# A decoder layer on one core: the part ahead of the batch loop written out as one order per engine

## The chip, the cores and the metric

The kernel runs on 1 core of one Trainium2 chip. The metric is device time in microseconds (us): the kernel before takes 984.03 us, the median of 3 runs (983.46 to 984.42). The core's engines run side by side and meet only at semaphores: TensorE (PE) multiplies matrices into PSUM, VectorE (DVE), ScalarE (ACT) and GpSimd (POOL) do elementwise work, and SyncE (SP) issues the DMA transfers. Each engine runs its own instructions in order, so whatever waits holds up everything behind it on the same engine.

## The reference

A decoder layer on 32 sequences of 56 tokens with 128 channels: self-attention, cross-attention over 1500 context rows per sequence with 16 heads of 8 channels, and a mixture of experts, with a normalisation after each.

```
x = layernorm(x + self_attention(x))            # single head, softmax over the queries, upper triangle
q = x @ Wq + bq;  k = ctx @ Wk + bk;  v = ctx @ Wv + bv      # 16 heads of 8
x = layernorm(x + softmax(q k^T / sqrt(8)) v @ Wo + bo)      # 32 batches, 56 x 1500 scores per head
x = layernorm(x + experts(x))                   # 8 experts, top 2, at most 560 tokens each
```

## The kernel before, in words

The work has three parts. **Ahead of the loop**, self-attention is computed in four quads of 448 tokens (8 sequences each). For a quad: project, score, exponentials on ACT, mask and normalise on DVE, multiply with the values, add the residual and take the statistics (`first_attended`, `statistics`); GpSimd raises the variance to the power -0.5 (`first_power`); DVE makes the norm's additive term, minus mean times that power (`first_shifted`); ACT writes the normalised rows (`first_norm`); PE transposes them (`first_crossed`) and projects the queries (`first_query`); ACT copies these twice, in full and as a rounded high half (`query_copy`), and GpSimd subtracts to get the low half (`low_queries`). SP then moves the halves of the queries by DMA into the stacked buffer `Qs_all`.

**The loop** handles one batch per period of 12 slots: `for b in range(-2, 2)`, a counted loop, and a written-out end. In period b, PE makes the scores of batch b from the stacked keys `K_st[par]` and stacked queries `Q_st`, ACT takes exponentials, PE multiplies with the values. Meanwhile the keys and values of batch b+2 are projected, and batch b+1's row maxima are found: 21 matmuls called pieces, each 128x500 into one of two PSUM banks and each reduced by DVE (`reduce_max`); then one small reduction, a turn by PE (`max_transposed`), a negation into `max_row`, and 7 small DMAs that put the row into `Q_st`. The stacked keys of the next batch go by 12 DMAs out of `K_hi` and `K_lo`; `K_lo` is one buffer for all batches, so ACT may write the next batch's keys there only when the four DMAs out of it have landed (semaphores `klo0`, `klo1`). Periods -2 and -1 have no scores; their slots prepare batches 0 and 1, and the late quads of self-attention are dropped between them at fixed slots (`if b == -2: if c == 8: ...`). **After the loop** come the experts and the last norm.

Two buffers tie things together. The high and low halves of all queries, `Q_hi` and `Q_lo`, lie in the space of `K_st[1]`, so batch 1's stacked keys may be loaded, and its row of ones (partition 96 of `K_st`) set, only when the DMAs out of the halves have landed (semaphore `qr`). The rows of ones are set by GpSimd, 6000 elements on one partition each, one in period -2 and one in period 0.

SP's queue around period 0 is: the row of batch 0 (7 DMAs), the halves of quads 1 to 3 (12), the copy of the normalised rows to DRAM (1), a wait on `qr`, then batch 1's stacked keys, four from `K_lo` and eight from `K_hi`.

## Time and profile before

| what | value |
|---|---|
| median of 3 runs | 984.03 us |
| the profiled execution's own time | 987.25 us |
| its span | 985.5 us |
| PE, DVE, ACT, POOL busy | 936.4, 712.7, 649.8, 356.4 us |
| mean granted TensorE clock | 0.972 |
| first score matmul of batch 0 | 76.02 us into the span |

The span runs from the first to the last recorded instruction; the execution's time is 1.75 us longer. Times below are us from the start of the span. A row of the timeline merges neighbouring instructions of one kind; what stands in brackets is the idle time in front of it and what ended that.

### The profile page before, as it was taken

To read this page: it belongs to the slowest core of one execution; us is meant where nothing else is said; L and a number is where in the kernel's file an instruction comes from. 1 tells how busy PE (TensorE), PEld (TensorE's weight loads), DVE (VectorE), ACT (ScalarE), POOL (GpSimd) and SP (SyncE) were. 2 spreads that over 40 slices of the span, in tenths; PEclk is the share of its full clock that TensorE was granted. 3 is DMA by queue.
4 is the path that set the end of the run, shared out by engine and by line. 5 is a ranking of instruction groups with operands and counts; after the bars stand their busy time and mean duration, and the time that the engine had idled before them with its cause. 6 is when DMAs were issued, how large, how long until landed. Compare 5 with 4: busy or idle time off the path is not lost.

```text
span 985.5 us, 28920 instructions
## 1 busy us (share of the span) xinstructions
PE 936.4 (95%) x10535; PEld 758.5 (77%) x10535; DVE 712.7 (72%) x1425; ACT 649.8 (66%) x1081; POOL 356.4 (36%) x326
## 2 busy tenths in 40 slices
PE   7766999999999999999999999999999899999995
PEld 5535788778777878878777878878777678999895
DVE  4574777777777777777777777777788847777997
ACT  6444777777777777777777777777776444545554
POOL 4543363322233333222233333222331404112992
PEclk9678999999999999999999999999999989999998
DMA  5509655666665555666665555666654201002331
GB/s 140 122 24 217 142 119 120 144 139 138 137 140 121 117 117 121 141 140 139 137 140 118 117 117 121 143 139 138 137 120 95 66 1 44 23 22 70 142 113 41
DMA packets 42857, 111.44 MB, mean 113 GB/s; under 512 B 15491, under 2 KB 24901, under 8 KB 42693
## 3 DMA queue, kind: packets, MB, share of 16 engines
q1 hardware_dynamic: 42804, 110.77, 49.5%
q8 instruction: 30, 0.49, 0.2%
q14 instruction: 23, 0.18, 0.1%
HBM read 32.23 MB, written 1.89 MB: 35 GB/s over the span
## 4 chain that ended last, share of the span: by engine, by line
PE 89%; DVE 5%; ACT 2%; SPq 1%; DMA 1%; issue 1%; POOL 0%; ACTq 0%; DVEq 0%
PE psum L1480 18%; PE psum L1427 17%; PE psum L1551 13%; PE psum L1526 8%; PE psum L1535 8%; PE psum L1555 4%; PE psum L1595 3%; PE psum L1597 2%; PE psum L1596 2%; PE psum L1608 2%; PE psum L1607 2%; PE psum L1609 2%; PE psum L1436 1%; DVE arena L937 1%; PE psum L1539 1%
## 5 line engine op out<-in xcount | busy, mean ns | idle before, releaser
L937 DVE TENSOR_REDUCE arena<-psum 128x1 f32<-128x500 f32 x672 | 445.9, 672 | 197.2 <-PE psum L1427 196.8
L715 ACT ACTIVATE arena<-psum 125x896 f32<-125x896 f32 x384 | 348.3, 916 | 110.2 <-PE psum L1480 99.0
L1427 PE MATMUL psum<-K_hi,Q_bd 128*128 128x500 f32 x672 | 319.3, 484 | 4.8 <-DVE arena L937 4.4
L519 POOL TENSOR_TENSOR arena<-arena,K_hi 128x500 fp32r<-128x500 f32 x96 | 123.1, 1284 | 377.5 <-ACT K_hi L730 377.5
L1480 PEld LDWEIGHTS psum<-Q_st,K_st 97*125 97x125 f32 x1536 | 222.6, 190 | 30.2 <-issue 10.9
L1480 PE MATMUL psum<-Q_st,K_st 97*125 97x224 f32 x1536 | 243.8, 281 | 1.5 <-issue 0.8
L1551 PE MATMUL psum<-arena 125*25 125x168 f32 x3072 | 172.2, 314 | 0.1
L1427 PEld LDWEIGHTS psum<-K_hi,Q_bd 128*128 128x128 f32 x672 | 128.7, 192 | 52.7 <-issue 24.9
L783 ACT ACTIVATE K_st<-psum 128x448 fp32r<-128x448 f32 x128 | 69.8, 545 | 80.4 <-PE psum L1597 78.9
L1555 PE MATMUL psum<-arena 125*9 125x56 f32 x3072 | 118.3, 215 | 0.0
L1555 PEld LDWEIGHTS psum<-arena 125*9 125x9 f32 x3072 | 94.9, 92 | 17.2
L1526 PEld LDWEIGHTS psum<-WvA,arena 97*125 97x125 f32 x768 | 100.7, 190 | 3.8
L1535 PE MATMUL psum<-arena,WkA 97*128 97x500 f32 x186 | 95.1, 593 | 7.1 <-ACT arena L728 7.1
L1526 PE MATMUL psum<-WvA,arena 97*125 97x128 f32 x768 | 101.1, 275 | 0.0
L1551 PEld LDWEIGHTS psum<-arena 125*25 125x25 f32 x3072 | 69.7, 104 | 33.9 <-issue 27.9
L1030 DVE SCALAR_TENSOR_TENSOR K_st<-psum,K_st 128x448 fp32r<-128x448 f32 x128 | 77.1, 617 | 13.2 <-ACT K_st L783 12.4
L728 ACT COPY arena<-psum 128x500 f32<-128x500 f32 x93 | 53.8, 579 | 46.1 <-PE psum L1427 21.8
L549 POOL TENSOR_TENSOR Q_st<-arena,four_heads 96x896 fp32r<-96x896 f32 x32 | 53.7, 1678 | 55.7 <-PE psum L1480 55.6
L744 ACT COPY arena<-psum 125x384 f32<-125x384 f32 x96 | 46.7, 487 | 23.1 <-PE psum L1526 19.9
L730 ACT CAST K_hi<-arena 128x500 fp32r<-128x500 f32 x93 | 56.8, 611 | 3.0
L531 POOL TENSOR_TENSOR Q_bd<-Qt_all,head_rows 128x896 fp32r<-128x896 f32 x32 | 54.1, 1692 | 2.9 <-ACT Qt_all L657 2.4
L961 DVE RECIPROCAL arena<-psum 128x112 f32<-128x112 f32 x64 | 53.8, 844 | 1.4 <-PE psum L1436 1.4
(252 smaller groups left out, 1030.4 us busy)
## 6 DMA issues: line engine op xcount, KB each, us to landing
K_st<-K_hi SPq DMA_DIRECT2D x256, 187.5 KB, 4.7
K_st<-arena SPq DMA_DIRECT2D x128, 187.5 KB, 3.4
arena<-in_ctx SPq DMA_DIRECT2D x32, 562.5 KB, 6.8
arena<-gate_rows SPq DMA_DIRECT2D x8, 896.0 KB, 4.3
arena<-in_L_ffn_W SPq DMA_DIRECT2D x16, 256.0 KB, 3.2
Q_st<-max_row SPq DMA_DIRECT2D x224, 0.5 KB, 1.7
arena<-K_st SPq DMA_DIRECT2D x12, 168.0 KB, 4.0
x_rows<-x_all SPq DMA_DIRECT2D x1, 896.0 KB, 7.6
```

The lines of the kernel that those rows point to most:

```text
L519: g.tensor_tensor(low.bitcast(F32R), low, K_hi[:, par, n * KB:n * KB + KB].bitcast(F32), ALU.subtract).then_inc(F["keys_low"], 1)
L715: a.activation(P2[c % NP].rearrange("p (n k) -> p n k", n=2), psum[0:CK, 2 + 2 * (c % 2):4 + 2 * (c % 2), 0:HQ // 2], ACT.Exp)\
L730: a.copy(K_hi[:, par, n * KB:n * KB + KB], K_lo[:, n * KB:n * KB + KB]).then_inc(F["keys_high"], 1)
L783: a.activation(h_hi[u % 2][:, f], bank[f][:, 0:QC], ACT.Relu).then_inc(S4["hidden_high"], 1)
L937: v.reduce_max(mx[:, n // NB, n % NB:n % NB + 1], bank_of(n)[:, 0:KB], AX.X).then_inc(F["piece_max_taken"], 1)
L1030: v.scalar_tensor_tensor(h_lo[k % 2][:, f], bank[f][:, 0:QC], 0.0, h_hi[k % 2][:, f].bitcast(F32), ALU.max, ALU.subtract)\
L1427: mm(bank_of(n)[:, 0:KB], Q_bd[:, p].rearrange("p h q -> p (h q)")[:, 128 * (n // NB):128 * (n // NB) + 128], K_hi[:, p, (n % NB) * KB:(n ...
L1480: last = mm(bank[2 + 2 * (c % 2) + g // 2][0:CK, 4 * S * (g % 2):4 * S * (g % 2) + 4 * S], K_st[0:DC + 1, par, g, c * CK:c * CK + CK], Q_s ...
L1526: last = mm(bank[7][0:CK, 128 * k:128 * k + 128], ctxT2[:, (par + ahead) % 2, CK * q:CK * q + CK], WvA[:], start=True, stop=True)
L1535: mm(bank[7][:, 0:KB], WkA[:], ctxT2[:, par, n * KB:n * KB + KB], start=True, stop=True).then_inc(F["keys_made"], 1)
L1551: mm(bank[6][32 * m:32 * m + V3, 0:3 * S], values[:, k, V3 * m:V3 * m + V3], weights_[:, 3 * S * m:3 * S * m + 3 * S], start=(k == 0), sto ...
L1555: last = mm(bank[6][32 * m:32 * m + V1, 3 * S:4 * S], values[:, k, 4 * V3 + V1 * m:4 * V3 + V1 * m + V1], weights_[:, (12 + m) * S:(13 + m ...
```

## The change

Periods -2 and -1 are gone; what they did stands as one written order per engine ahead of a loop that begins at b = 0, built from the same helpers (`piece`, `value_project`, `key_project`, `turn`, `piece_max`, `row_max`, `row_out`, `key_copy`, `values_copy`, `spread_queries`, `stack_queries`, `load_keys`, `load_row`). The high and low halves of a quad's queries lie in that quad's own buffers, in place of its values and attention weights. DVE sets three quarters of `K_st[0]`'s row of ones as its first instruction, GpSimd the rest and all of `K_st[1]`'s at the end of its constants. GpSimd makes the additive term of the norm (`shift`), ahead of the loop and in the last norm; DVE gives it minus the mean (`minus`). The products of `xWo` with the permutation move behind the last query.

```diff
-            for b in range(-2, 2):
-                period(b, b % 2, b // 2)
+            for b in range(2):
+                period(b, b, 0)
...
-        Q_hi, Q_lo = [K_st[:, 1].rearrange("p g k -> p (g k)")[:, a:a + B * S] for a in (0, B * S)]
+        def query_half(n, o):
+            place, base_ = (arena[:], start) if n == 0 else (outputs_place, (n - 1) * FIRST_WORDS)
+            return place[:, base_ + o:base_ + o + QC]
...
+            sp.wait_ge(F["keys_high"], NB + PRIME)
+            load_keys(0, (0, 1))
+            sp.wait_ge(F["keys_low"], NB + PRIME)
+            load_keys(0, (2,))
+            sp.wait_ge(S1["queries_split"], 1)
...
+            sp.wait_ge(F["max_row_ready"], 1 + PRIME)
+            load_row(0)
+            sp.wait_ge(S1["queries_split"], NQ)
...
-                    if isinstance(b, int) and b == 0:
-                        sp.wait_ge(D_["qr"], 16 * 3 * HG)
...
+            step(g.memset(K_st[DC:DC + 1, 0, HG - 1].bitcast(F32), 1.0))
+            step(g.memset(K_st[DC:DC + 1, 1].rearrange("p g k -> p (g k)").bitcast(F32), 1.0))
...
+            def shift(S_, base, n):
+                pool.wait_ge(S_["rstd_ready"], n + 1 + base)
+                g.tensor_tensor(quads3[n].shift, quads3[n].minus, quads3[n].rstd, ALU.mult).then_inc(S_["shift_ready"], 1)
...
-                    pool.wait_ge(D_["qr"], 16 * 3 * HG)
-                    pool.wait_ge(F["queries_spread"], 3 + PRIME)
-                    step(g.memset(K_st[DC:DC + 1, 1].rearrange("p g k -> p (g k)").bitcast(F32), 1.0))
...
             crossed_copy(1)
-            act.wait_ge(F["ones_ready"], 1 + PRIME)
+            act.wait_ge(D_["klo0"], 16 * HG)
+            key_copy(1, 1, 0, bank[7])
+            first_norm(2)
...
+                if shifts:
+                    v.tensor_scalar(q.minus, q.mv[:, :, 0], -1.0, None, ALU.mult)
...
-            def first_shifted(n):
-
-                dve.wait_ge(S1["rstd_ready"], n + 1)
-                v.scalar_tensor_tensor(quads3[n].shift, quads3[n].mv[:, :, 0], -1.0, quads3[n].rstd, ALU.mult, ALU.mult).then_inc(S1["shift_ready"], 1)
...
+            v.memset(K_st[DC:DC + 1, 0, 0:HG - 1].rearrange("p g k -> p (g k)").bitcast(F32), 1.0).then_inc(F["ones_ready"], 1)
...
+            for n in range(8):
+                piece_max(0, n)
+            first_attended(3)
+            for n in range(8, PIECES):
+                piece_max(0, n)
+            row_max(0)
+            row_out(0)
```

Line numbers change with the edit: the code around L1427 (pieces) is L1414 after it, L1526 is L1421, L1535 is L1426, L937 is L946, L645 is L669, L657 is L681.

On ACT, before, from the last value copy ahead of batch 0's keys to quad 0's queries (L664/L666 copy a third of the keys and round it, L639 copies attention weights, L627 values, L645 writes the norm, L651 copies its transpose, L657/L659 copy and round the queries):

```order
L633 ACTIVATE OS_all,arena<-OS_all,arena 112x112 x4
L664 COPY arena<-psum 128x500
L666 CAST K_hi<-arena 128x500
L664 COPY arena<-psum 128x500
L666 CAST K_hi<-arena 128x500
L664 COPY arena<-psum 128x500
L666 CAST K_hi<-arena 128x500
L639 COPY OS_all<-psum 112x448
L645 ACTIVATE x_all<-arena 112x128 x4
L627 COPY OS_all<-psum 112x512
L651 COPY arena<-psum 128x448
L657 ACTIVATE Qt_all<-psum,bq_col 128x448
```

The same stretch now, from the last exponentials to quad 0's queries:

```order
L657 ACTIVATE OS_all,arena<-OS_all,arena 112x112 x4
L651 COPY OS_all<-psum 112x512
L688 COPY arena<-psum 128x500
L690 CAST K_hi<-arena 128x500
L651 COPY OS_all<-psum 112x512
L669 ACTIVATE x_all<-arena 112x128 x4
L663 COPY OS_all<-psum 112x448
L675 COPY arena<-psum 128x448
L688 COPY arena<-psum 128x500
L690 CAST K_hi<-arena 128x500
L681 ACTIVATE Qt_all<-psum,bq_col 128x448
```

One third of batch 0's keys now stands ahead of the last exponentials, one behind them, and one behind quad 0's norm.

On GpSimd, before, from quad 0's power to batch 0's stacked queries (L508 is the power, L519 a low half of keys, L531 spreads the queries of one batch for the pieces, L513 a low half of queries, L549 stacks the queries):

```order
L508 TENSOR_TENSOR arena<-arena,minus_half 112x4
L519 TENSOR_TENSOR arena<-arena,K_hi 128x500 x3
L508 TENSOR_TENSOR arena<-arena,minus_half 112x4
L531 TENSOR_TENSOR Q_bd<-Qt_all,head_rows 128x896
L513 TENSOR_TENSOR K_st<-Qt_all,K_st 128x448
L536 MEMSET K_st 1x6000
L508 TENSOR_TENSOR arena<-arena,minus_half 112x4
```

The same stretch now:

```order
L522 TENSOR_TENSOR arena<-arena,minus_half 112x4
L526 TENSOR_TENSOR arena<-arena 112x4
L547 TENSOR_TENSOR arena<-arena,K_hi 128x500 x3
L522 TENSOR_TENSOR arena<-arena,minus_half 112x4
L526 TENSOR_TENSOR arena<-arena 112x4
L535 TENSOR_TENSOR Q_bd<-Qt_all,head_rows 128x896
L531 TENSOR_TENSOR arena<-Qt_all,arena 128x448
L522 TENSOR_TENSOR arena<-arena,minus_half 112x4
L526 TENSOR_TENSOR arena<-arena 112x4
```

Each power is followed by the additive term (L526), and the row of ones is gone from between the quads.

On SP, now, from batch 0's stacked keys to batch 1's (L378 issues the row, L395 the halves of quads 1 to 3, L396 the copy to DRAM); before, the four from `arena`, which is `K_lo`, stood ahead of the eight from `K_hi`, and the last two rows waited on `qr`:

```order
L372 DMA K_st<-K_hi 32x1500 x8
L372 DMA K_st<-arena 32x1500 x4
L386 DMA arena<-arena 32x448 x12
L352 DMA arena<-in_ctx 96x1500
L378 DMA Q_st<-max_row 1x16x8 x7
L395 DMA arena<-OS_all 32x3x448 x12
L396 DMA x_rows<-x_all 112x2048
L372 DMA K_st<-arena 32x1500 x4
L372 DMA K_st<-K_hi 32x1500 x8
```

## Rows read from the trace of the kernel before

**Rows 1.** Windows: us, busy us of PE, PEld, DVE, ACT, POOL (instructions), clock, DMA share, GB/s.

```profile
24.00:36.00 12.00, 5.86 (x23) 4.58 (x23) 5.95 (x15) 5.55 (x12) 6.95 (x7) 0.59 0.60 134
...
76.00:107.60 31.60, 24.39 (x294) 18.90 (x294) 14.03 (x23) 16.25 (x26) 13.83 (x7) 0.89 0.83 194
...
160.60:187.00 26.40, 26.40 (x332) 20.71 (x320) 19.14 (x35) 20.15 (x32) 9.11 (x7) 1.00 0.61 133
```

**Rows 2.** Timeline of SP: start us, us, issuing line, times.

```profile
70.26 4.32 SPq L390 DMA_DIRECT2D Q_st<-max_row  x7
74.63 7.58 SPq L367 DMA_DIRECT2D arena<-K_st  x12
82.25 0.59 SPq L395 DMA_DIRECT2D x_rows<-x_all  x1
86.46 3.18 SPq L378 DMA_DIRECT2D K_st<-arena  x4
```

**Rows 3.** The chain that ended last, 81 to 87 us.

```profile
81.61 4.77 DMA arena<-K_st
```

**Rows 4.** Timeline of ACT.

```profile
21.42 0.57 ACT L664 COPY arena<-psum 128x500 f32<-128x500 f32 x1
22.02 0.61 ACT L666 CAST K_hi<-arena 128x500 fp32r<-128x500 f32 x1
...
27.81 1.65 ACT L645 ACTIVATE x_all<-arena 112x128 f32<-112x128 f32 x4 [2.52 <-DVE arena L875]
...
92.72 0.58 ACT L728 COPY arena<-psum 128x500 f32<-128x500 f32 x1 [9.84 <-DMA K_st<-arena]
```

**Rows 5.** Timeline of PE.

```profile
31.14 1.86 PE L1366 MATMUL psum<-arena,xWq_sb 128*128 128x448 f32 x2 [0.62 <-ACT arena L651]
...
36.42 0.77 PE L1427 MATMUL psum<-K_hi,Q_bd 128*128 128x500 f32 x1
...
76.02 0.67 PE L1480 MATMUL psum<-Q_st,K_st 97*125 97x224 f32 x4 [0.83 <-issue]
...
93.35 2.04 PE L1535 MATMUL psum<-arena,WkA 97*128 97x500 f32 x2 [7.08 <-ACT arena L728]
```

**Rows 6.** Timeline of POOL.

```profile
10.55 0.66 POOL L478 COPY four_heads<-head_rows 32x4 f32<-32x4 f32 x3
...
22.78 1.39 POOL L508 TENSOR_TENSOR arena<-arena,minus_half 112x4 f32<-112x4 f32 x1 [11.12 <-DVE arena L838]
24.14 3.62 POOL L519 TENSOR_TENSOR arena<-arena,K_hi 128x500 fp32r<-128x500 f32 x3
...
33.82 1.69 POOL L531 TENSOR_TENSOR Q_bd<-Qt_all,head_rows 128x896 fp32r<-128x896 f32 x1 [2.38 <-ACT Qt_all L657]
...
36.66 5.09 POOL L536 MEMSET K_st<- 1x6000 f32 x1
```

**Rows 7.** Timeline of DVE.

```profile
20.03 1.13 DVE L867 SCALAR_TENSOR_TENSOR arena<-psum,arena 112x128 f32<-112x128 f32 x4
...
24.28 3.50 DVE L875 SCALAR_TENSOR_TENSOR arena<-arena 112x4 f32<-112x4 f32 x1 [0.91 <-POOL arena L508]
...
70.70 3.88 DVE L937 TENSOR_REDUCE arena<-psum 128x1 f32<-128x500 f32 x6 [0.47 <-PE psum L1427]
...
767.51 1.11 DVE L843 TENSOR_SCALAR x_all<-x_all,arena 112x128 f32<-112x128 f32 x4
...
774.61 4.52 DVE L843 TENSOR_SCALAR x_all<-x_all,arena 112x128 f32<-112x128 f32 x4
```

**Rows 8.** Windows of 2 us after PE stopped (columns as in rows 1).

```profile
88.00:90.00 2.00, 0.00 (x0) 0.00 (x0) 0.00 (x0) 0.00 (x0) 2.00 (x1) 1.00 0.84 199
90.00:92.00 2.00, 0.00 (x0) 0.00 (x0) 0.00 (x0) 0.00 (x0) 1.92 (x2) 0.76 0.94 222
```

**Rows 9.** Timeline of ACT and POOL in the last norm.

```profile
977.11 5.18 ACT L814 ACTIVATE x_all<-psum,arena 112x128 f32<-112x128 f32 x14 [6.27 <-DVE arena L1212]
...
980.06 1.01 POOL L561 TENSOR_TENSOR arena<-arena,minus_half 112x4 f32<-112x4 f32 x1 [0.48 <-DVE arena L838]
```

More of the change, by code:

```diff
@@ L1382, in _ @@
             first_scores(3)
[L1383 to L1394 removed]
+            first_attend(0)
@@ L1406, in _ @@
+            mm(bank[6][:, 128:256], perm[:, SLOTS - 1, :], w_sb["xWo"][:], start=True, stop=True)
             for s in range(SLOTS - 1):
-                last = mm(bank[7][:, 256 + s:257 + s], perm[:, s, :], ones[:, 0:1], start=True, stop=True)
+                last = mm(bank[6][:, 256 + s:257 + s], perm[:, s, :], ones[:, 0:1], start=True, stop=True)
             last.then_inc(w_ps, 1)
-            pe.wait_ge(S1["weights_copied"], NQ)
-            pe.wait_ge(consts, 3)
+            pieces1(2, 3)
@@ L1523, in period @@
                             pe.wait_ge(F["values_copied"], b * NB + (ahead * NB + n) + PRIME)
-                        for k in range(4):
-                            q = 4 * n + k
-                            last = mm(bank[7][0:CK, 128 * k:128 * k + 128], ctxT2[:, (par + ahead) % 2, CK * q:CK * q + CK], WvA[:], start=True, stop=True)
-                        last.then_inc(F["values_made"], 1)
-                    if c in K_SLOTS and has(b, 2) and not (isinstance(b, int) and b == -2):
+                        value_project((par + ahead) % 2, n)
+                    if c in K_SLOTS and has(b, 2):
                         n = K_SLOTS.index(c)
```

458 lines of the change are left out of this document (251 added, 207 removed).

## The prediction

> **What bounds the kernel now.** I read the page first, then windows by stage, the chain of waits over the first 110 us, and the timeline of each engine there. The loop is full: a period of 26.4 us has PE busy for 26.40 us at clock 1.00 [rows 1], and the change leaves the loop's content alone. What is thin is the beginning. From 24 to 36 us PE is busy for 5.86 of 12 us at clock 0.59; and period 0, the first with scores, takes 31.60 us with PE busy for 24.39 [rows 1]. So the question is how much sooner the work up to the end of period 0 gets done.
>
> Three waits make up the thin part. First, quad 0: its additive term takes DVE 3.50 us for four elements per partition, from 24.28 to 27.78, exactly until GpSimd's three low halves of keys (24.14 to 27.76) are through [rows 6, 7]; ACT's norm starts at 27.81 [rows 4]. Second, the 21 pieces of batch 0: the first at 36.42, the row only at 70.26, because the pieces are dealt out over slots, and batch 0's scores follow at 76.02, 5.8 us behind the row's first DMA [rows 2, 5]. Third, a stop inside period 0: ACT waits 9.84 us to write keys over K_lo, until 92.72, for batch 1's four DMAs out of it, and PE 7.08 us behind it until 93.35 [rows 4, 5]. Those four are issued at 86.46, behind 12 DMAs (74.63) and one large copy (82.25), after a wait of 3.6 us in which the twelve land (the last was issued at 81.61 and took 4.77) [rows 2, 3].
>
> The trace thus names the moment from which everything later is shifted one for one: ACT's write at 92.72. It lies 22.46 us behind the row's first DMA at 70.26. I need two numbers: when the row is ready in the new order, and how long the new queue takes from there.
>
> **When the row is ready.** I walked the new order of each engine with the durations of the rows. Up to quad 0's statistics, scores come ahead of the values on PE and a weight copy ahead of a value copy on ACT; that brings the statistics forward by 1.4 us, to 21.3 (before: 20.03, four residual adds in 1.13, then 1.5 of statistics [rows 7]). My step here: an add plus statistics is 2.65 us. The power takes 1.39 and is ready at 22.7 [rows 6].
>
> The additive term on GpSimd: no row has such a multiplication. From above it is the power on the same shape, 1.01 to 1.39 us; from below the 32x4 copies, 0.66/3 = 0.22 [rows 6, 9]. I take 0.25, as the multiplication computes nothing like a power. In quad 0 either end is covered: ACT is not there yet. It ends the last exponentials at 21.9 and has a value copy (0.57, the size of a key copy), a key copy with its rounding (1.11 as overlapped) and a value copy ahead, so the norm runs from 24.2 to 25.9 (1.65) [rows 4]. Transposes at the slow clock 1.0, a copy 0.55, the query product 1.86 and its copy (0.6, like a key copy) lead to 30.1 [rows 4, 5]. But GpSimd has the third low half of keys in front of the spread: ACT makes that key only after quad 0's norm, by 28.7; then 1.2 for the low half, 1.0 power, 0.25 term, and the spread from 31.2 to 32.9 (1.69) [rows 6]. PE is then in a value projection at the slow clock until 33.7, and DVE in quad 2's adds and statistics from 32.05 to 34.7. So the first reduction starts at 34.7, where before it was a little behind 36.42.
>
> From there DVE has 21 reductions of 0.65 (3.88/6) and one add with statistics: 13.6 + 2.65 = 16.3 us, to 51.0 if nothing else waited [rows 7]. It will: 1.3 us at pieces 1 and 2, where quad 1's transposes stand between; then ACT becomes the late one. From 42.9 it has, in this order and each waiting for the last: transposed rows 0.55, key 1.2, norm 1.65, key 1.2, queries 1.2, rows 0.55, norm 1.65, key 1.2, queries 1.2, rows 0.55, together 10.95, and 2.2 us of waits for PE between, so 56.05. PE makes the last query product (0.9), one piece (0.4) and the turn (0.4), DVE the negation (0.3): row ready at 58.05 us. Against 70.26 that is 12.2 us earlier. I hold this number to 2.5 us either way.
>
> **From the row to ACT's write.** The row 4.37, twelve halves 7.62 and the copy 0.6 put the first of the four DMAs at 70.65 [rows 2]. The wait of 3.6 us is gone from SP. What is late next is the transfers themselves: after PE stopped, the DMA engines were 84 to 94% busy [rows 8] with just this backlog. From below: ACT's write 6.26 us after the first issue, as before (86.46 to 92.72), gives 76.9. From above: the same backlog at the same pace, 22.46 us behind the row, gives 80.5. The idle share in 6 us, some 0.08, is worth 0.5 us. I take 80.0, the upper end less that, because the rows show the engines nearly full. ACT writes then, 12.7 us earlier than at 92.72.
>
> The Trainium skill, DMA: Bandwidth & Descriptors, section Queues, rings and completion order, says that each DMA engine takes descriptors in the order of its ring, so the four cannot pass the large copy in front of them. By that rule the upper end holds, by latency alone the lower; the rows at 84 to 94% lean to the rule.
>
> Does PE get there in time? After the turn it has nine pieces of batch 1, two value projections and the xWo products; DVE's pace of 0.65 and its copies bring it to 66.8. Up to its stop it needed 10.2 us from 76.02 (its last matmul ended at 86.3), so it arrives at 77.0 and waits 3.5 us instead of 7.08 [rows 5]. PE has slack: the row is what counts.
>
> **The clock.** Before, PE's clock read 1.00 at 88 to 90 us and 0.76 at 90 to 92, PE having done nothing since 86.3 [rows 8]; that is a fall to the lower level (1.2 GHz) during the wait, and the first product after it took 2.04 us for two passes, where a warm one takes half. A stop of 3.5 us ends before the point at which this one fell. What that saves lies between 0 (ACT begins its backlog of exponentials only at 92.72 and may be the slower one anyway) and 2.0 (the first product 1.0, and four smaller groups behind it some 0.25 each); I take 1.2, by the product, which PE alone makes.
>
> **Smaller parts.** The rows of ones: GpSimd's two of 5.09 us leave the middle, and 7500 elements at 0.85 ns each (5.09/6000) take 6.4 us from 11.7 on; its wait of 11.12 us ahead of 22.78 shows the room [rows 6]. DVE's 4500 elements at its start: no row; at the same pace 3.8 us, done before 5.5 us when DVE is first needed; 0, or +0.3 at worst. The last norm: ACT's 14 pieces run without a break from 977.11 to 982.29 [rows 9]. They can now start at 974.5, but the last two still wait for the power of 980.06 to 981.07 and then a term of 0.25: end 982.2, gain 0. With a term of 1.0 us each, four terms and powers in a row on GpSimd end it 1.7 us later.
>
> **The sum.** -12.7 (row and queue) - 1.2 (clock) + 0 (last norm) = -13.9 us. The profiled execution would go from a span of 985.5 and a time of 987.25 to 971.6 and 973.35. The median of the runs lies 3.2 us below the profiled execution, so 984.03 - 13.9 = 970.1 us.
>
> **The rivals.**
> - Late row, 0.28. DVE and GpSimd get in each other's way again. For: four adds of 1.11 us took 4.52 at 774.61, scalar operations on SBUF, like the new `minus` and the variance's epsilon, and they lay beside GpSimd's products [rows 7]. The statistics of quad 2 can now end while GpSimd does spread and low half (1.69 + 1.1 us), and those of quad 3 beside another spread (1.69). Together the row is 4.5 us later, gain 9.4, time 974.6. Against: by my walk GpSimd is idle at 34.4, but by only 0.4 us.
>   The Trainium skill, SBUF — State Buffer, section Who interferes with whom, has this as a rule: VectorE instructions with two SBUF inputs, or in a two-port mode such as `tensor_scalar`, and GpSimd instructions lock each other out for a whole instruction. By that rule removing L875 helps and adding `minus` is exposed in the same way; the 3.50 and 4.52 us agree.
> - Early keys, 0.17. The four DMAs land by latency at 76.9, and PE's arrival at 77.0 becomes the bound. Gain 15.8 + 1.2 = 17.0, time 967.0. Against: [rows 8].
> - Long terms in the last norm, 0.05: 1.7 us back, 971.8.
> - Slower than before, 0.03. ACT now waits for klo0 (batch 0's four DMAs out of K_lo) ahead of batch 1's first key, and behind that wait stand norms 2 and 3 and all the queries that the row needs. SP issues those four last, after eight others; by my walk they are issued by 37.0, land at about 40.5, and ACT comes at 43.9. Every us beyond 43.9 is one in the total. It turns the sign only from a landing at 57.8, 17 us late; at 60 us it would be 986.
> - No change, 0.02: a new wait in period 0 or 1 eats all of it, 984.
>
> The forecast itself, with the row at 56 to 60 us and the keys behind the copy, has 0.45. Its own range is 967.5 to 972.5. With the late row at up to 974.6 and early keys to 966, the range is 965.5 to 974.8. A measurement of this kernel tells about 0.2% (2 us) from no change: faster 0.95, same 0.02, slower 0.03.
>
> **What would show it.** Right: no DVE operation of several us ahead of the pieces; norm 0 on ACT at about 24.2; the row's first DMA near 58; the four K_lo DMAs issued right behind the copy at about 70.6 with no gap, and landing near 80; ACT's write there; PE's wait about 3.5 us at clock 1.00 afterwards; then every period shifted by the same 14 us and as long as before; the last ACT group ending as far from the end as now. Wrong: the row near 54 or 62; landing near 77; or a loop period of another length, which nothing here accounts for.

## The result, and the profile after

The changed kernel takes 980.11 us (median of 10 runs, 976.82 to 983.06) beside 983.88 us for the kernel before (10 runs). The ratio is 0.9957, with a 95% interval of 0.9939 to 0.9975: it is faster, by 0.43% or 4.2 us. Forecast were 970.1 us and a gain of 13.9. The sign held; the time lies outside the range.

Its profiled execution has a span of 981.2 us (before 985.5) and a time of 982.91. The page's totals:

```profile
PE 934.3 (95%) x10535; PEld 753.6 (77%) x10535; DVE 737.5 (75%) x1426; ACT 647.0 (66%) x1081; POOL 350.3 (36%) x334
```

PE has nearly the work that it had (936.4 us before), but DVE has 25 us more (712.7 before) for one instruction more (1426 after 1425). That is the first hint: something makes DVE's instructions longer.

**The beginning.** DVE before, where it turns the sign of quad 1's maxima, four elements per partition (L853, which is L885 now):

```profile
14.56 0.17 DVE L853 TENSOR_SCALAR arena<-arena 112x4 f32<-112x4 f32 x1
```

DVE after, at the same work, and at the end of quad 0's statistics (L870):

```profile
14.52 3.66 DVE L885 TENSOR_SCALAR arena<-arena 112x4 f32<-112x4 f32 x1
14.70 3.49 DVE L890 TENSOR_TENSOR arena<-arena,causal 112x448 f32<-112x448 f32 x1
15.24 2.94 DVE L891 RECIPROCAL arena<-arena 112x4 f32<-112x4 f32 x1
...
25.13 0.17 DVE L869 TENSOR_SCALAR arena<-arena 112x4 f32<-112x4 f32 x1
25.20 0.16 DVE L870 TENSOR_SCALAR arena<-arena 112x4 f32<-112x4 f32 x1
```

And GpSimd's beside it, with PE's wait:

```profile
13.06 5.09 POOL L495 MEMSET K_st<- 1x6000 f32 x1
25.52 1.26 POOL L522 TENSOR_TENSOR arena<-arena,minus_half 112x4 f32<-112x4 f32 x1 [7.37 <-DVE arena L870]
26.86 0.20 POOL L526 TENSOR_TENSOR arena<-arena 112x4 f32<-112x4 f32 x1
```

```profile
18.35 0.97 PE L1366 MATMUL psum<-ident,arena 112*112 112x112 f32 x4 [3.63 <-DVE arena L890]
```

The stall of 3.50 us at L875 is gone; GpSimd's new term takes 0.20 us. But a new stall of 3.66 us stands ten microseconds earlier, at the sign of quad 1's maxima, and all three rows end at 18.18, when GpSimd's memset of the row of ones ends (18.15). The same operation of quad 0 took 0.84 us instead of 0.17, from 12.19 to 13.03, where GpSimd's first memset (1500 elements, 11.66 to 13.00) ends. Quad 0's statistics end at 25.36 instead of at the forecast 21.3.

**From the row to period 0.** SP, then ACT and PE; they answer to [rows 2, 4, 5]:

```profile
62.10 5.31 SPq L378 DMA_DIRECT2D Q_st<-max_row  x7
67.46 7.80 SPq L395 DMA_DIRECT2D arena<-OS_all  x12
75.30 0.59 SPq L396 DMA_DIRECT2D x_rows<-x_all  x1
75.94 4.74 SPq L372 DMA_DIRECT2D K_st<-arena  x4
```

```profile
86.83 0.58 ACT L688 COPY arena<-psum 128x500 f32<-128x500 f32 x1 [9.92 <-DMA K_st<-arena]
```

```profile
87.46 2.04 PE L1426 MATMUL psum<-arena,WkA 97*128 97x500 f32 x2 [7.17 <-ACT arena L688]
```

The windows of the wait (columns as in [rows 1]; the clock is the third number from the end):

```profile
80.00:82.00 2.00, 0.28 (x2) 0.00 (x0) 0.99 (x2) 0.00 (x0) 0.00 (x0) 1.00 1.06 362
82.00:84.00 2.00, 0.00 (x0) 0.00 (x0) 0.00 (x0) 0.00 (x0) 0.00 (x0) 0.55 0.99 195
84.00:86.00 2.00, 0.00 (x0) 0.00 (x0) 0.00 (x0) 0.00 (x0) 0.00 (x0) 0.50 1.05 231
```

The row comes 8.16 us earlier and ACT's write of the keys 5.89 us earlier. PE's wait is as long as before (7.17 after 7.08) and the clock falls in it again. The chain of waits in this stretch, by line, says what lies between the row and the keys:

```profile
by line: SPq L395 24.4%; DMA K_st<-arena 23.1%; SPq L378 16.8%; SPq L372 12.3%; PE psum L1426 6.8%; issue 4.1%; PE psum L1401 3.4%; PE psum L1414 2.1%; SPq L396 2.0%; ACT arena L688 1.9%; ACT OS_all L675 1.5%; PE psum L1431 1.1%; DVE max_ro
```

SP issues 7 + 12 + 1 DMAs without a gap, about 0.7 us each, and behind them the four out of `K_lo` take 10.9 us from the first issue to ACT's write, on DMA engines that read 0.99 to 1.06 busy.

**The loop and the end.** The sums of the attention weights mark the loop's first and last full period. Before, then after:

```profile
L1436 PE MATMUL psum<-arena,sum_rows x64: 350/351/457, 108.3 to 798.4; 128*128 128x224 f32 x64
```

```profile
L1545 PE MATMUL psum<-arena,sum_rows x64: 350/351/457, 102.6 to 794.0; 128*128 128x224 f32 x64
```

5.7 us are gained at the first sum and 4.4 at the last. A period takes 22.15 us before and 22.26 after; what differs in it is DVE's scaling of the outputs. GpSimd's low keys and this scaling start within 0.15 us of each other. Before, DVE comes first:

```profile
227.21 0.38 DVE L964 SCALAR_TENSOR_TENSOR OS_all<-arena 128x224 f32 x1
...
271.50 0.38 DVE L964 SCALAR_TENSOR_TENSOR OS_all<-arena 128x224 f32 x1
```

```profile
227.35 1.36 POOL L519 TENSOR_TENSOR arena<-arena,K_hi 128x500 fp32r<-128x500 f32 x1 [10.18 <-ACT K_hi L730]
```

After, GpSimd does:

```profile
222.08 1.38 DVE L1018 SCALAR_TENSOR_TENSOR OS_all<-arena 128x224 f32 x1
...
266.59 1.38 DVE L1018 SCALAR_TENSOR_TENSOR OS_all<-arena 128x224 f32 x1
```

```profile
221.96 1.25 POOL L547 TENSOR_TENSOR arena<-arena,K_hi 128x500 fp32r<-128x500 f32 x1 [9.98 <-ACT K_hi L690]
```

Two periods take 44.29 us before and 44.51 after. The groups of the counted loop say that this is so all the way (busy, mean ns of one), before and after:

```profile
L964 DVE SCALAR_TENSOR_TENSOR OS_all<-arena 128x224 f32 x26 | 9.9, 382 | 0.0
```

```profile
L1018 DVE SCALAR_TENSOR_TENSOR OS_all<-arena 128x224 f32 x26 | 36.0, 1385 | 0.0
```

26 us more for the same 26 instructions: that is DVE's longer busy time. Most of it disappears in DVE's idle time; 0.11 us per period doesn't. (That the scaling causes these 0.11 us is shown by e7 below.)

The last norm, which [rows 9] showed to be one uninterrupted group, now starts sooner and ends no sooner, as forecast:

```profile
969.06 1.50 ACT L844 ACTIVATE x_all<-psum,arena 112x128 f32<-112x128 f32 x4 [3.55 <-POOL arena L526]
973.14 3.77 ACT L844 ACTIVATE x_all<-psum,arena 112x128 f32<-112x128 f32 x10 [2.57 <-POOL arena L526]
```

From the last sum to the end of the span it is 187.1 us before and 187.2 after.

**The account of the two profiled executions.** +5.7 at the first sum. -2.65 from there to the scaling at 670.29 before and 667.24 after (561.99 us before, 564.64 after: the longer periods). +1.3 over the loop's last periods (128.1 and 126.8 us: the clock, see the end of this document). -0.1 behind the loop. Together 4.3, the difference of the spans.

### The profile page after: what moved, and what is told of

Same layout as the page of the kernel before. It is cut to its first block, busy times and chain, and to the rows that moved or that the text cites. A ratio compares the mean times of both kernels' runs of the same rounds, so it can differ in the third digit from the quotient of the medians.

```text
span 981.2 us, 28874 instructions
## 1 busy us (share of the span) xinstructions
PE 934.3 (95%) x10535; PEld 753.6 (77%) x10535; DVE 737.5 (75%) x1426; ACT 647.0 (66%) x1081; POOL 350.3 (36%) x334
## 4 chain that ended last, share of the span: by engine, by line
PE 90%; DVE 4%; ACT 2%; SPq 2%; issue 1%; DMA 1%; POOL 0%; ACTq 0%; DVEq 0%
PE psum L1590 18%; PE psum L1414 18%; PE psum L1655 13%; PE psum L1421 8%; PE psum L1426 8%; PE psum L1659 4%; PE psum L1682 3%; PE psum L1683 2%; PE psum L1684 2%; PE psum L1695 2%; PE psum L1694 2%; PE psum L1696 2%; PE psum L1545 1%; PE psum L1431 1%; SPq L395 1%
## 5 line engine op out<-in xcount | busy, mean ns | idle before, releaser
L946 DVE TENSOR_REDUCE arena<-psum 128x1 f32<-128x500 f32 x672 | 443.0, 671 | 176.9 <-PE psum L1414 176.7
L1414 PE MATMUL psum<-K_hi,Q_bd 128*128 128x500 f32 x672 | 310.0, 470 | 7.0 <-DVE arena L946 4.2
L547 POOL TENSOR_TENSOR arena<-arena,K_hi 128x500 fp32r<-128x500 f32 x96 | 119.9, 1249 | 407.3 <-ACT K_hi L690 407.3
L1414 PEld LDWEIGHTS psum<-K_hi,Q_bd 128*128 128x128 f32 x672 | 128.2, 191 | 64.9 <-issue 27.1
L1426 PE MATMUL psum<-arena,WkA 97*128 97x500 f32 x192 | 99.0, 597 | 7.3 <-ACT arena L688 7.2
L1421 PEld LDWEIGHTS psum<-WvA,arena 97*125 97x125 f32 x768 | 99.8, 189 | 3.8
L1421 PE MATMUL psum<-WvA,arena 97*125 97x128 f32 x768 | 100.4, 274 | 0.0
L1655 PEld LDWEIGHTS psum<-arena 125*25 125x25 f32 x3072 | 69.5, 104 | 34.1 <-issue 32.9
```

The lines of the kernel that those rows point to most:

```text
L547: g.tensor_tensor(low.bitcast(F32R), low, K_hi[:, par, n * KB:n * KB + KB].bitcast(F32), ALU.subtract).then_inc(F["keys_low"], 1)
L946: v.reduce_max(mx[:, n // NB, n % NB:n % NB + 1], bank_of(n)[:, 0:KB], AX.X).then_inc(F["piece_max_taken"], 1)
L1414: mm(bank_of(n)[:, 0:KB], Q_bd[:, par].rearrange("p h q -> p (h q)")[:, 128 * (n // NB):128 * (n // NB) + 128], K_hi[:, par, (n % NB) * KB ...
L1421: last = mm(bank[7][0:CK, 128 * k:128 * k + 128], ctxT2[:, par, CK * q:CK * q + CK], WvA[:], start=True, stop=True)
L1426: mm(into[:, 0:KB], WkA[:], ctxT2[:, par, n * KB:n * KB + KB], start=True, stop=True).then_inc(F["keys_made"], 1)
L1655: mm(bank[6][32 * m:32 * m + V3, 0:3 * S], values[:, k, V3 * m:V3 * m + V3], weights_[:, 3 * S * m:3 * S * m + 3 * S], start=(k == 0), sto ...
```

## The experiments

All are compared with the kernel before on the same chip. Positions (us into the span) of each profiled execution:

| run | row's first DMA | key write by ACT | first sum | last sum | span | median | ratio to before |
|---|---|---|---|---|---|---|---|
| before | 70.26 | 92.72 | 108.3 | 798.4 | 985.5 | 983.88 | |
| changed | 62.10 | 86.83 | 102.6 | 794.0 | 981.2 | 980.11 | 0.9957 |
| e0 changed, again | 60.24 | 84.51 | 100.3 | 787.6 | 974.9 | 978.50 | 0.9956 |
| e1 ones later | 56.91 | 81.14 | 97.0 | 788.6 | 975.6 | 976.89 | 0.9901 |
| e3 sign with two inputs | 55.17 | 79.46 | 94.9 | 783.7 | 972.8 | 974.54 | 0.9904 |
| e4 term on DVE again | 63.28 | 87.53 | 105.2 | 795.4 | 982.5 | 984.12 | 0.9990 |
| e9 before + ones at time 0 | 74.96 | 98.31 | 113.4 | 799.2 | 985.8 | 988.79 | 1.0056 |
| e7 scaling earlier | 60.03 | 84.38 | 100.0 | 787.8 | 975.1 | 976.88 | 0.9929 |
| e2 keys first | 60.43 | no wait | 99.0 | 787.9 | 975.4 | 980.49 | 0.9955 |
| e6 halves behind row 1 | 61.90 | no wait | 92.6 | 791.5 | 980.5 | 980.07 | 0.9957 |
| e12 copy later | 61.50 | 84.36 | 100.9 | 789.2 | 976.3 | 980.42 | 0.9953 |
| e10 halves split | 61.74 | no wait | 92.4 | 788.9 | 976.3 | 977.08 | 0.9912 |
| e8 three edits | 56.44 | no wait | 88.5 | 784.8 | 971.9 | 973.43 | 0.9887 |
| e11 three edits, split | 55.30 | no wait | 88.4 | 780.4 | 969.6 | 966.51 | 0.9808 |

The key write is that of batch 1's first slot; where it did not wait, the stop lies later. Single executions of one kernel differ by up to almost 10 us, mostly by the clock at the end of the loop; so gains are read from the ratios, and what an edit does from the positions.

**e0, the changed kernel again.** 

> The changed kernel once more, unchanged, so that the others have a neighbour on the same chip. If the gain is what the first comparison says: ratio 0.9957, 4.2 us under the kernel before. If who comes first in the loop (GpSimd's low parts, 0.12 us ahead of VectorE's scaling) is settled by the program and not by chance, VectorE's scaling takes 1.38 us in most periods again (0.38 in the kernel before), and the time between the first and the last sum is 691.4 us, against 690.2. If it is chance, some of this is gone.

Measured: ratio 0.9956 (0.9931 to 0.9982), and the scaling takes 1.38 us again in 26 of 26. Who comes first in the loop is settled by the program: it was so in all seven other runs that keep the changed kernel's loop (1382 to 1387 ns in each of e1 to e4, e6, e10 and e12), and in e9, which keeps the loop of the kernel before, DVE came first (382 ns). The time from the first to the last sum was 687.3 us, not 691.4: 4.1 us less with periods just as long. So there is a third thing in the loop that varies from one execution to the next.

**e1, the rows of ones later.** 

> One edit: GpSimd's two memsets of ones (1.34 and 5.09 us) stand behind the second spread of queries, in GpSimd's 7.95 us of idle time ahead of the norm of quad 3. Theory A (the memset of 1x6000 holds VectorE's small tensor_scalar and what is behind it for 3.66 us, at a place where all wait for it): the negation of quad 1 takes 0.17 us instead of 3.66, quad 0's statistics end at 21.4 instead of 25.36, the first reduction of piece maxima starts at 34.7 instead of 38.63, the row's first DMA at 58.1 instead of 62.10, and the end comes 4 us earlier: 976.1 by the changed kernel's 980.1, ratio to before 0.992. Rival B (what comes after is bound by the transfers or by the loop, so that the 4 us are lost behind): the row's DMA at 58.1, yet ScalarE's write of the keys stays near 86.8 or the first sum near 102.6, ratio 0.9957. Rival C (the small operations are late for another reason, such as code loading or the wait for the scores): the negation still takes over 3 us, row at 62.1.

```diff
-            step(g.memset(K_st[DC:DC + 1, 0, HG - 1].bitcast(F32), 1.0))
-            step(g.memset(K_st[DC:DC + 1, 1].rearrange("p g k -> p (g k)").bitcast(F32), 1.0))
...
             spread_queries(1, 1)
+            pool.wait_ge(F["queries_spread"], 2 + PRIME)
+            step(g.memset(K_st[DC:DC + 1, 0, HG - 1].bitcast(F32), 1.0))
+            step(g.memset(K_st[DC:DC + 1, 1].rearrange("p g k -> p (g k)").bitcast(F32), 1.0))
```

DVE in this run, quad 1's sign and mask:

```profile
15.22 0.17 DVE L886 TENSOR_SCALAR arena<-arena 112x4 f32<-112x4 f32 x1
15.29 0.62 DVE L891 TENSOR_TENSOR arena<-arena,causal 112x448 f32<-112x448 f32 x1
```

The memset moved to 38.50, beside DVE's reductions and residual adds, which read PSUM or two inputs and did not stretch (0.63 us for each reduction). The row's first DMA came at 56.91, 3.3 us ahead of the repeat and 5.2 ahead of the first profile; everything up to the first sum moved by 3.3 to 5.7. Ratio 0.9901 (0.9869 to 0.9933), as theory A had it at 0.992. B and C fall: the 4 us were not absorbed behind, and the cause was the memset.

**e3, the memset left, the operation changed.** 

> One edit: the sign of the maxima is turned by a scalar_tensor_tensor with both inputs in SBUF, -2 x + x, instead of a tensor_scalar with one; the memsets of ones stay at time 0. Theory A (GpSimd's memset shuts out what VectorE reads over both of its ways into SBUF from one tensor, and not an operation that reads two): the turned sign of quad 1 takes 0.17 us beside the 5.09 us memset instead of 3.66, the causal mask (two inputs) behind it 0.6 instead of 3.49, and the reciprocal behind that (one input) is still held to the memset's end at 18.15. ScalarE's exponentials of quad 1 start up to 3.5 us earlier; the end moves by 0 to -3.5 us, as the reciprocal is waited for or not. Rival B (the memset shuts out every operation of VectorE): all three still end at 18.15, ratio 0.9957. Rival C (not the memset at all): the three are late however they are written.

```diff
-                v.tensor_scalar(quads3[n].nm, quads3[n].nm, -1.0, None, ALU.mult)
+                v.scalar_tensor_tensor(quads3[n].nm, quads3[n].nm, -2.0, quads3[n].nm, ALU.mult, ALU.add)
```

GpSimd, then DVE, in this run:

```profile
13.07 5.09 POOL L495 MEMSET K_st<- 1x6000 f32 x1
```

```profile
13.95 0.16 DVE L885 SCALAR_TENSOR_TENSOR arena<-arena 112x4 f32<-112x4 f32 x1
14.03 0.62 DVE L890 TENSOR_TENSOR arena<-arena,causal 112x448 f32<-112x448 f32 x1
14.57 0.17 DVE L891 RECIPROCAL arena<-arena 112x4 f32<-112x4 f32 x1
```

The memset runs from 13.07 to 18.16 as before, and none of the three waits. So it is not the memset as such, and not DVE as such, but the pair of this memset and a `tensor_scalar`. The two engines meet not only at semaphores, then: an instruction that waits for no semaphore can be held by an instruction of the other engine. Expected was that the reciprocal would still be held; it was not. In the first profile the mask and the reciprocal only stood behind the sign. The ratio is 0.9904 (0.9871 to 0.9936), the same as in e1, by another way. Rivals B and C fall.

The Trainium skill, SBUF — State Buffer, section Who interferes with whom, says that VectorE with two SBUF inputs contends with a GpSimd instruction that reads SBUF and not with one that only writes it, while `tensor_scalar` in a two-port mode contends with any. By that rule the traces agree: a memset reads nothing, and the two-input form passes it in 0.16 us where `tensor_scalar` took 3.66; beside GpSimd's low keys, which read, the two-input scaling took 1.38 us instead of 0.38.

**e9, this part alone on the kernel before.** 

> One part of the change alone, on the kernel before: GpSimd's 5.09 us memset of batch 0's row of ones is moved from 36.66 us to right behind the constants (about 11.7 to 16.8 us). Theory A (there it holds VectorE's small tensor_scalar and reciprocal, and all behind them, for up to 4 us, while at 36.66 it delayed only low parts and a norm's power): statistics of quad 0 are 2 to 4 us later, and the end comes 0 to 4 us later, ratio 1.000 to 1.004; a VectorE operation between 12 and 17 us takes over 2 us. Rival B (the memset costs nothing there): no such operation, and the end is up to 2 us earlier as the queries' low parts of quad 1 come 5 us sooner, ratio 0.998 to 1.000.

```diff
-                    step(g.memset(K_st[DC:DC + 1, 0].rearrange("p g k -> p (g k)").bitcast(F32), 1.0))
...
+            step(g.memset(K_st[DC:DC + 1, 0].rearrange("p g k -> p (g k)").bitcast(F32), 1.0))
             def later_constants():
```

GpSimd, then DVE, in this run:

```profile
11.82 5.09 POOL L482 MEMSET K_st<- 1x6000 f32 x1 [0.15 <-POOL sum_rows L451]
```

```profile
12.84 4.10 DVE L854 TENSOR_SCALAR arena<-arena 112x4 f32<-112x4 f32 x1
13.74 3.20 DVE L850 SCALAR_TENSOR_TENSOR OS_all<-psum,other_batch 112x448 f32<-112x448 f32 x1
17.00 0.62 DVE L853 TENSOR_REDUCE arena<-OS_all 112x4 f32<-112x448 f32 x1
```

The same stall in the other kernel: 4.10 us to the memset's end at 16.91, the row 4.7 us later, ratio 1.0056 (1.0035 to 1.0077). Theory A, slightly more than it allowed. Moving a row of ones to idle time, costed at nothing, alone makes the kernel slower.

**e4, the norm's term on DVE again.** 

> One part of the change undone: the additive term of the first norm (mean times reciprocal deviation, with its sign) is made by VectorE again with one scalar_tensor_tensor of two SBUF inputs, the rest of the first part stays. Theory A (beside GpSimd's low keys such an operation waits, as the one of 3.50 us in the kernel before did): the term of quad 0 takes over 1 us and up to 3.6, the first norm starts 1 to 3.5 us later than at 27.1, VectorE's work behind it too, the row is 1 to 4 us later than 62.1, and the end 1 to 4 us later: 981 to 984, ratio 0.997 to 1.000. Rival B (the term's place is off the path here): ratio 0.9957.

```diff
-                shift(S1, 0, n)
...
+            def first_shifted(n):
+                dve.wait_ge(S1["rstd_ready"], n + 1)
+                v.scalar_tensor_tensor(quads3[n].shift, quads3[n].mv[:, :, 0], -1.0, quads3[n].rstd, ALU.mult, ALU.mult).then_inc(S1["shift_ready"], 1)
```

DVE in this run:

```profile
28.41 0.93 DVE L906 SCALAR_TENSOR_TENSOR arena<-arena 112x4 f32<-112x4 f32 x1
```

The row comes at 63.28 and the median is 984.12, ratio 0.9990 (0.9971 to 1.0010), theory A. The stretched operation itself is a small part (0.93 us, under the expected range): the statistics of quads 1, 2 and 3 come 1.3, 2.6 and 3.1 us later than in e0 as well. How the rest divides between the wait for the power and what stands behind it was not separated.

**e2, e6, e12, e10: where the transfers stand.** These four change only SP's order. 

> One edit: SP's 12 DMAs of batch 1's stacked keys stand right behind the 7 of the row, ahead of the 12 of the query halves and the copy of the scratch. Theory A (ScalarE's write of the keys, and so TensorE's stop of 7.17 us, hangs on the 12 large DMAs that stand ahead, 9 us of full DMA engines): ScalarE's write comes at 86.83 - 8.5 = 78.4, TensorE's stop at 80.28 to 87.46 is gone, the clock stays up for 1.2 us more, and the end comes 7 to 8.4 us earlier: 972.5, ratio 0.989. Rival B (the keys' own landing, 10.9 us after their issue, and the row's packets set it): ScalarE's write at 84 to 86, gain 1 to 3 us, ratio 0.993 to 0.995. Rival C (the halves, now late, hold the stacked queries of batch 1): the stop only moves behind period 0, ratio 0.9957.

```diff
             load_row(0)
+            sp.wait_ge(F["keys_low"], 2 * NB + PRIME)
+            load_keys(1, (2, 0, 1))
             sp.wait_ge(S1["queries_split"], NQ)
```

PE in this run:

```profile
97.56 1.15 PE L1592 MATMUL psum<-Q_st,K_st 97*125 97x224 f32 x4 [6.93 <-issue]
```

The stop at 80 us is gone and one of 6.93 us stands at 90.6, ahead of batch 1's first scores, which need the second row; its DMAs were issued at 84.14, behind the halves and the copy. (GpSimd waited for the halves too, 3.64 us, but its stacked queries were ready at 91.3, and the keys had been issued by 74.0; so the row is the likely one of the three. The profile names no releaser for this wait, and no run separates them.) The ratio is 0.9955: no gain, the outcome of rival C, with the row in the place of the stacked queries.

> One edit to the changed kernel: SP's 12 DMAs of the query halves of quads 1 to 3 and the copy of the scratch stand behind the row of batch 1, at the end of period 0, and not ahead of its keys. Theory A (about 9 us of full DMA engines lie between the first row and the first scores of batch 1, and whatever stands last in them is what TensorE waits for: the keys in the changed kernel, the second row in the run with the keys first, which stopped TensorE for 6.93 us at 90.6 instead of at 80.3): with the halves behind both, neither is waited for, TensorE's stop of 7.17 us and its slow clock behind it are gone or under 2 us, and the first sum of the attention loop stands at 102.6 - 7 - 1.5 = 94, the end at 972 (ratio 0.987 to 0.989). Rival B (the second row lands late whatever stands ahead of it, since 7 DMAs of one partition each take 13.4 us from the first issue to the last landing): the stop stays at 5 us or more, ratio 0.9957. Rival C (the halves, now 20 us later, hold GpSimd's stacked queries of batch 2 or the scaling of batch 0): the stop comes back one period later, ratio 0.9957.

```diff
-            sp.wait_ge(S1["queries_split"], NQ)
...
-            sp.dma_start(x1_rows, x1_all[:]).then_inc(x1_saved, 16)
...
                     load_row(1 - par)
+                if isinstance(b, int) and b == 0:
+                    later_halves()
```

ACT in this run:

```profile
107.76 0.58 ACT L692 COPY arena<-psum 128x500 f32<-128x500 f32 x1 [9.03 <-DMA K_st<-arena]
```

The first sum does come at 92.6, 10 us sooner than in the changed kernel, better than theory A asked for. Then PE stops for 6.27 us at 102, behind ACT's wait for batch 2's keys, and the gain is given back: ratio 0.9957 (0.9943 to 0.9970). That is rival C's outcome, the stop one period later, but through another buffer than it named. A took it that nobody waits for what stands behind the halves, and `K_lo` is one buffer for all batches, so in each period ACT waits for the four DMAs issued next. The windows of this run show what a better order has to fill:

```profile
84.00:88.00 4.00, 4.00 (x70) 3.50 (x60) 2.55 (x6) 3.40 (x7) 2.90 (x2) 1.00 0.03 5
...
96.00:100.00 4.00, 4.00 (x34) 3.00 (x36) 2.53 (x5) 2.45 (x4) 0.00 (x0) 1.00 1.09 204
```

A DMA share of 0.03 at 84 to 88, and full engines at 96 to 100.

> One edit to the changed kernel: the copy of the scratch (0.92 MB) stands behind the row of period 1 instead of ahead of batch 1's keys. Theory A (the wait of ScalarE's key write is a debt of transfers): the wait shrinks by the copy's time at full engines, about 2.6 to 3 us, from 9.92 to 7, TensorE's stop from 7.17 to 4.3, and the end comes 2.7 us earlier plus up to 1 us of clock: 977, ratio 0.9925. Rival B (the copy's large packets lie on queues beside the small ones and cost them nothing): the stop stays at 7 us, ratio 0.9957.

```diff
-            sp.dma_start(x1_rows, x1_all[:]).then_inc(x1_saved, 16)
...
+                if isinstance(b, int) and b == 1:
+                    sp.dma_start(x1_rows, x1_all[:]).then_inc(x1_saved, 16)
```

ACT's wait fell from 9.92 to 8.05 us and PE's stop from 7.17 to 5.30, so 1.9 us of 2.7 expected; beside e0, where they were 9.47 and 6.71, it is 1.4. From the row to the key write it is 22.9 us instead of 24.7 (24.3 in e0). The ratio, 0.9953 (0.9931 to 0.9975), tells no gain. A is right on the mechanism; on the time the run is inconclusive, as 1.4 to 1.9 us are inside the interval.

> One edit to the changed kernel, to SP's order alone: batch 1's keys right behind the first row, then 4 of the 12 DMAs of the query halves, the second row, the other 8, and the copy of the scratch a period later. Theory A (between the first row and period 1 the DMA engines have more to carry than the time leaves them, so wherever the 2.06 MB of halves and the 0.92 MB of the copy stand together, what is behind them stops TensorE once, for 6.3 to 7.2 us: keys 1, row 1 or keys 2; in the run with the halves behind the second row the engines then stood nearly idle from 80 to 91 us): a third of the halves moves into that idle time and the copy out of the way, so the debt of about 7 us falls by 3.4 + 2.6 us, the stop is 0 to 2 us long, the clock stays up, and the end is 6 to 8 us earlier than the changed kernel's: 973, ratio 0.989. Rival B (each such stop has its own cause, a landing time of 10 us for small DMAs): a stop of 6 us or more stays somewhere between 75 and 125 us, ratio 0.9957.

```diff
             load_row(0)
+            load_keys(1, (2, 0, 1))
+            later_halves((0,))
...
+                if isinstance(b, int) and b == 0:
+                    later_halves((1, 2))
+                if isinstance(b, int) and b == 1:
+                    sp.dma_start(x1_rows, x1_all[:]).then_inc(x1_saved, 16)
```

ACT, then PE in this run:

```profile
102.87 0.58 ACT L697 COPY arena<-psum 128x500 f32<-128x500 f32 x1 [4.33 <-DMA K_st<-arena]
```

```profile
103.50 1.10 PE L1435 MATMUL psum<-arena,WkA 97*128 97x500 f32 x2 [1.57 <-ACT arena L697]
```

One stop of 1.57 us is left. Ratio 0.9912 (0.9882 to 0.9942): about 4 us under the changed kernel, half of what A expected. B falls: the small DMAs have no landing time of their own that forces such a stop. What A overstated is the clock. In the windows behind this stop PE is busy all the time, and the granted clock (third number from the end) reads 0.56 and 0.59:

```profile
104.00:108.00 4.00, 4.00 (x13) 2.71 (x12) 1.53 (x3) 3.60 (x6) 2.35 (x2) 0.56 1.03 202
108.00:112.00 4.00, 4.00 (x54) 2.54 (x53) 0.86 (x2) 2.10 (x3) 1.57 (x4) 0.59 0.60 130
```

An estimate from windows of 2 us, PE's busy time times what its clock lacked of 1.00: 3.4 us were lost behind this stop of 1.57 us, and 2.5 us behind the changed kernel's of 7.17. The low level costs no less behind the short stop than behind the long one.

**e7, the scaling earlier in the loop.** 

> One edit to the changed kernel, in the loop: VectorE's scaling of the outputs stands two reductions earlier, so that it doesn't start 0.11 us behind GpSimd's low keys. Theory A (GpSimd's low keys and VectorE's two-input scaling shut each other out; in the kernel before VectorE came first and took 0.38 us, in the changed one GpSimd did and the scaling took 1.38, which makes two periods 44.52 us instead of 44.29): the scaling takes 0.38 us in every period, two periods take 44.29 us or less, and the end comes 28 x 0.115 = 3.2 us earlier, ratio 0.9925. Rival B (the reductions moved behind the scaling are late for TensorE, which writes the next pieces): two periods stay at 44.5, ratio 0.9957. Rival C (the longer period has another cause, as in TensorE's own order): the scaling takes 0.38 and the periods stay.

```diff
                     taken(b, c, EARLY_PIECES)
+                    if c == 5 and has(b, -1):
+                        dve.wait_ge(F["sums_inverted"], 2 * b + PRIME)
...
                     taken(b, c, MID_PIECES)
```

DVE, then GpSimd, in this run:

```profile
216.80 0.38 DVE L1005 SCALAR_TENSOR_TENSOR OS_all<-arena 128x224 f32 x1
...
261.16 0.38 DVE L1005 SCALAR_TENSOR_TENSOR OS_all<-arena 128x224 f32 x1
```

```profile
218.78 1.26 POOL L547 TENSOR_TENSOR arena<-arena,K_hi 128x500 fp32r<-128x500 f32 x1 [9.94 <-ACT K_hi L690]
```

The two are 2 us apart, and the scaling takes 0.38 us in the counted loop. Measured over 23 periods, from the third sum of the weights to the 26th, a period takes 22.17 us here, 22.16 in the kernel before and in e9, and 22.26 to 22.28 in the changed kernel and the eight runs that keep its loop. Ratio 0.9929 (0.9916 to 0.9943); theory A said 0.9925. (In the table the time from the first to the last sum is no shorter here than in e0, because the loop's last periods, which vary by the clock, took 3 us more.) So the changed kernel lost some 3 us in its loop, whose instructions were the same and in the same order: only their timing against each other had moved, by a quarter of a microsecond. Why the loop of the kernel before settled with DVE first was not tried. A later or an earlier start of the loop is not enough: e9's first sum is 5 us later than before and DVE stays first, and with first sums from 92.4 to 105.2 us GpSimd stays first in all eight runs.

**e8 and e11, the edits together.** 

> Three edits to the changed kernel together: the turned sign with two inputs, the halves behind the second row, the scaling two reductions earlier. If the three costs are separate, their gains add: 5 + 8 + 3.2 = 16 us under the changed kernel, 964 by its 980.1, ratio 0.979. If the first two share a bound (the transfers), less than 13 of it comes: 967 to 970. If the earlier scaling brings nothing: 967.

> Three edits to the changed kernel together: the turned sign with two inputs, SP's order with the halves split and the copy a period later, and the scaling two reductions earlier in the loop. If the three are separate costs, the gains add: 5 + 7 + 3.2 = 15 us under the changed kernel, 965, ratio 0.980. If the transfers only move their stop again, it is the 973.4 of the earlier run with three edits, ratio 0.9887.

e8 (sign of e3, SP's order of e6, scaling of e7) reached 973.43 us, ratio 0.9887 (0.9870 to 0.9905): within its interval what the changed kernel's 0.9957 becomes with the gains of e3 and e7 (0.9876), with nothing from e6, as e6 alone says. e11 (the same with e10's order) reached 966.51 us, ratio 0.9808 (0.9781 to 0.9836), or about 19 us under the kernel before and 13.6 under the changed one; 965 was expected. Taken off 0.9957, the gains that e3, e7 and e10 show by themselves give 0.9831, which lies in this interval: the three costs are separate and add up.

## Why the prediction was wrong

**The mechanisms that held.** L875's stall is gone and the term on GpSimd costs 0.20 us (forecast 0.25). SP goes through without its wait. PE arrives at its stop at 80.3 (forecast 77.0, on a row 4 us sooner). The last norm is neutral. With the memset out of the way, the walk of the beginning is right up to the first norm: statistics of quad 0 end at 22.3 in e1 and 21.1 in e3 (forecast 21.3), and norm 0 starts at 24.65 and 23.38 (24.2). From there the walk was too long: from these statistics to the row's first DMA it is 34.6 and 34.1 us, where 36.75 was forecast, so the row comes at 56.9 and 55.2 instead of at 58.05.

**"Smaller parts: the rows of ones", costed at 0: measured more than 5 us.** This is the step that failed first. It looked at GpSimd's own idle time (11.12 us, [rows 6]) and found room, which there was. It did not ask what DVE does in that time. In the kernel before, the same memset lay at 36.66 to 41.75 beside reductions from PSUM and an operation with two SBUF inputs, which was not held:

```profile
37.00 0.15 DVE L875 SCALAR_TENSOR_TENSOR arena<-arena 112x4 f32<-112x4 f32 x1
```

At 13.06 it lies beside a `tensor_scalar`, and PE waits 3.63 us behind that. The ratios of e1, e3 and e9 put the cost at 5.2 to 5.5 us, and the row comes at 60.0 to 62.1 us in the seven profiles that have this stall with the rest of the beginning unchanged, and at 55.2 to 56.9 in the four without it (e1, e3, e8, e11). In the changed kernel's profile the statistics are 4.06 us later than forecast and the row 4.05. That these agree is luck: part of the delay is hidden by the walk, which was too long behind the statistics. The rival of the late row had the mechanism, and cited its rule without the condition that is given with e3 above, on two inputs beside an instruction that only writes; but it put the stall at the adds and statistics of quads 2 and 3, where [rows 7] suggested it; there one epsilon step of quad 2 took 1.07 us instead of 0.17, at 37.57. It was not applied to each instruction that the change moves.

**"From the row to ACT's write", 22.0 us: measured 24.7, wrong by 2.8.** The upper end had been thought to be the old pace, 22.46. But [rows 2] has the issue of the row at 4.32 us and here it is 5.31, the first of the four DMAs is issued 13.84 us behind the row's first rather than 12.6, and the landing behind it takes 10.9 us, where 9.35 had been allowed, on engines that are full: 1.2 us of the error are the issue and 1.5 the landing. In e0, e1, e3 and e7 the whole stretch takes 24.2 to 24.4 us, so about 0.4 us of the 2.8 belong to the one execution. Removing SP's wait of 3.6 us only moved that wait from SP's queue to the DMA engines' queues. The runs e2, e6 and e10 say it more generally: from the row of batch 0 to period 2 the transfers are a debt that is paid wherever it stands, until some of it is put into idle time.

**"The clock", 1.2 us: measured 0.** From ACT's write to the first sum it is 15.6 us before and 15.8 after. The gain followed from the wait of 3.5 us. With the two errors above PE waited 7.17 us. But the argument itself is weak too. From one trace (fall in 90 to 92 us, PE idle since 86.3) it concluded that a shorter stop would keep its clock; after, the clock read 0.55 in 82 to 84 with PE idle since 80.3, and in e10 it fell around a stop of 1.57 us.

At the first sum these three make 4.05 + 2.8 + 1.2 = 8.05 of the 8.2 us by which the gain fell short (13.9 - 5.7).

**"The loop ... the change leaves the loop's content alone": true, and the conclusion wrong by some 3 us.** The forecast shifted every period and kept its length. It named another period length as something that would prove it wrong, and that occurred: 22.26 us instead of 22.15. There was also a plain misreading: the window of 26.4 us in [rows 1] is not one period, which takes 22.15 us. No term hung on that number, but with the real period in hand, the scaling and the low keys 0.14 us apart would have been seen.

## What to carry to other kernels

Moving an instruction into its engine's idle time is not free if it can hold what another engine runs then, as GpSimd's memset held DVE's sign for 3.66 us: list what the other engine runs in that interval, form by form, before costing the move at nothing, and remember that changing the form (a second input, 0.16 us) can be worth as much as moving the instruction. Where a trace shows two such instructions in a loop starting within 0.15 us of each other, a change ahead of the loop can swap them, as it did here, so put them apart on purpose. A wait for transfers that is removed from a queue comes back at the next buffer unless the bytes go into time in which the DMA engines are idle.

## What the runs showed of the hardware

**One kernel, two times.** Eleven runs of e0 lie from 975.8 to 985.4 us; those at a mean clock of 0.984 or more took 975.8 to 980.2, those at 0.978 or less 983.0 to 985.4. The profiles place most of this at one spot: the end of the attention loop, where PE is busy for about 7 of 10 us. The windows behind that, in the kernel before, the changed one and e0:

```profile
780.29:790.29 10.00, 9.43 (x131) 7.47 (x130) 5.71 (x22) 4.61 (x6) 2.34 (x2) 0.68 0.08 24
```

```profile
777.24:787.24 10.00, 9.43 (x123) 7.74 (x125) 6.17 (x22) 4.45 (x5) 2.35 (x2) 0.67 0.13 42
```

```profile
775.02:785.02 10.00, 9.44 (x172) 8.18 (x174) 6.04 (x22) 6.46 (x8) 2.35 (x2) 1.00 0.11 34
```

The same work, the granted clock at 0.68 and 0.67 in two and 1.00 in the third; in the next 10 us it is 0.63, 0.92 and 1.00. From the last scaling of the loop's regular part to the last sum it is 128.1, 126.8 and 122.6 us. What decides which of them an execution gets was not found. A comparison of two single profiles of this kernel is thus uncertain by some 4 us for this alone, as much as the whole change brought.

**A tiny operation is held to the end of the other engine's.** A `tensor_scalar` of 112x4 elements, 0.17 us by itself, took 3.66 us, and 4.43 in e10, up to the end of the other engine's instruction. That one wrote 6000 elements of one partition, at 0.85 ns each. What stands in a row behind the held instruction is stretched in the record too, so the first row that is too long is the one to look at.
